# Low halves of an attention factor by negation and adding DMAs, eight f32 tiles in the ring

### Which function is being tuned?

```python
hW = h @ W                                  # per head, 3 heads
hp = (node_adj > 0) @ hW ; hm = (node_adj < 0) @ hW
e_plus = leaky_relu(concat([hp, hm], axis=1) @ a, 0.2)[:, 0]
att = where(edge_adj > 0, e_plus[None, :], -9e15)
att = softmax(att, axis=1)
edge_support = edge_support + (att * edge_adj) @ hW
```

### What was edited?

The ring of f32 tiles has eight places instead of four, in the free half of the first area of the mask, and its tiles no longer hold the factor's column: the columns' halves are made once, by two instructions on VectorE. From unit 10 (counted from 0) on, VectorE negates the high half into the low half's place, a DMA adds that into the f32 tile, and a third DMA casts the sum into the low half's place. VectorE's mask product is a unit ahead of its clamps, and its f32 tiles run up to seven units ahead. From unit 8 on VectorE clamps at least one tile in every unit (it did in six units). The loads of h1 are requested before those of the gate weights and biases.

```diff
...
     PARTS = 3
-    FB = 4
+    FB = 8
     S_COLS = PARTS * H
...
             m16 = sb("m16", [P, T, CW], BF16, back_scope)
-            full = sb("full", [P, FB, Q, F1], F32, back_scope)
-            sb("room", [P, T * (F + 3) + (SLW + 4) * TB - T * CW // 2 - FB * Q * F1 - 2 * CW], F32, back_scope)
+            sb("room", [P, T * (F + 3) + (SLW + 4) * TB - T * CW // 2 - 2 * CW], F32, back_scope)
             est = sb("est", [P, 2, CW], F32, back_scope)
...
         uw = mask[:, 1, :, :].bitcast(BF16)
+        full = mask[:, 0, :, CW:TB].bitcast(F32).rearrange("p (n t) f -> p n t f", t=Q)
         xh = mask[:, 2:4, :, :].rearrange("p c t i -> p (c t i)")[:, 0:T * H * 2 * F1 * 2].bitcast(F16)\
...
-        ACT_TILES = {GU + 2: 3, GU + 5: 3, 2 * GU + 2: 3, 2 * GU + 4: 3, NU - 2: 2, NU - 1: 2}
+        ACT_TILES = {n: 2 if n in (GU + 2, GU + 5, NU - 2, NU - 1) else 3 for n in range(GU, NU)}
...
             return sum(act_tiles(m) for m in range(n))
+        BY_DMA = 10
+        def landed(n, parts):
+            before = sum(3 if m >= BY_DMA else 1 for m in range(2, n) if m % FB == n % FB)
+            return half_in[n % FB], 16 * (before + parts)
+        def part(s, n):
+            return xh[:, s, n // GU, unit_rows(n), 0:F]
         G_R, G_Z, G_H, G_I = 4, 5, 6, 7
...
         half_in = [sem(f"f_half_in{k}") for k in range(FB)]
+        negated = sem("f_negated")
         exps_done, rt_ready, rows_done, nrow_act, nrow_dve = (sem("e_exps_done"), sem("e_rt_ready"), sem("e_rows_done"),
...
+            sp.wait_ge(sums_done, 2)
+            h1_back(1)
+            h1_back(2)
+            sp.wait_ge(h1_stored, 16 * C1)
+            h1_back(C1 - 1)
             for k, weight in enumerate((e_wih_t, e_whh_t)):
...
                 sp.dma_start(wn[k], weight.rearrange("p (g f) -> p g f", f=F)).then_inc(wn_in, 16)
-            sp.wait_ge(sums_done, 2)
-            h1_back(1)
-            h1_back(2)
-            sp.wait_ge(h1_stored, 16 * C1)
-            h1_back(C1 - 1)
             sp.wait_ge(exps_done, 1)
...
             def high_part(n):
-                o, r = divmod(n, GU)
                 pool.wait_ge(full_ready, n + 1)
-                pool.dma_start(xh[:, 0, o, unit_rows(n), :], full[:, n % FB, :, :]).then_inc(half_in[n % FB], 16)
-            for n in range(2, NU):
+                pool.dma_start(part(0, n), full[:, n % FB, :, :]).then_inc(half_in[n % FB], 16)
+            def less_high(n):
+                pool.wait_ge(negated, n - BY_DMA + 1)
+                pool.dma_start(full[:, n % FB, :, :], part(1, n), accum_op=ALU.add).then_inc(half_in[n % FB], 16)
+            def low_cast(n):
+                pool.wait_ge(*landed(n, 2))
+                pool.dma_start(part(1, n), full[:, n % FB, :, :]).then_inc(half_in[n % FB], 16)
+            for n in range(2, BY_DMA):
                 high_part(n)
+            for n in range(BY_DMA, NU + 3):
+                if n < NU:
+                    high_part(n)
+                if BY_DMA <= n - 2 < NU:
+                    less_high(n - 2)
+                if BY_DMA <= n - 3 < NU:
+                    low_cast(n - 3)
...
                 act.wait_ge(full_ready, n + 1)
-                act.activation(xh[:, 0, o, unit_rows(n), :], full[:, n % FB, :, :], ACT.Copy).then_inc(half_ready, 1)
+                act.activation(part(0, n), full[:, n % FB, :, :], ACT.Copy).then_inc(half_ready, 1)
...
             v.tensor_copy(est[:, 1, :], bank[1]).then_inc(est_dve, 1)
-            step.free(v.memset(h1f[:, :, F:F1], 1.0))
-            step.free(v.memset(h1_last[:, F:F1], 1.0))
             for b in range(2):
...
+            def factor_columns():
+                high, low = (xh[:, s, :, :, F] for s in range(2))
+                step(v.tensor_copy(high, g_all))
+                step.free(v.tensor_tensor(low, g_all, high, ALU.subtract))
             def whole_part(n):
...
                     v.wait_ge(h1_stored, 16 * C1)
-                if n >= FB:
+                if n >= FB + BY_DMA:
+                    v.wait_ge(*landed(n - FB, 3))
+                elif n >= FB:
...
                 if u < GU - 1:
-                    v.tensor_tensor(full[:, n % FB, :, :], h1f[:, rows, :],
-                                    g_all[:, o, rows].unsqueeze(2).to_broadcast([P, Q, F1]), ALU.mult).then_inc(full_ready, 1)
+                    v.tensor_tensor(full[:, n % FB, :, :], h1f[:, rows, 0:F],
+                                    g_all[:, o, rows].unsqueeze(2).to_broadcast([P, Q, F]), ALU.mult).then_inc(full_ready, 1)
                     return
                 few = slice(rows.start, rows.stop - 1)
-                step.free(v.tensor_tensor(full[:, n % FB, 0:Q - 1, :], h1f[:, few, :],
-                                          g_all[:, o, few].unsqueeze(2).to_broadcast([P, Q - 1, F1]), ALU.mult))
-                v.tensor_scalar(full[:, n % FB, Q - 1, :], h1_last, g_all[:, o, T - 1:T], None, ALU.mult).then_inc(full_ready, 1)
+                step.free(v.tensor_tensor(full[:, n % FB, 0:Q - 1, :], h1f[:, few, 0:F],
+                                          g_all[:, o, few].unsqueeze(2).to_broadcast([P, Q - 1, F]), ALU.mult))
+                v.tensor_scalar(full[:, n % FB, Q - 1, :], h1_last[:, 0:F], g_all[:, o, T - 1:T], None, ALU.mult)\
+                    .then_inc(full_ready, 1)
...
-                    v.wait_ge(half_in[n % FB], 16 * ((n - 2) // FB + 1))
-                v.tensor_tensor(xh[:, 1, o, unit_rows(n), :], full[:, n % FB, :, :], xh[:, 0, o, unit_rows(n), :],
-                                ALU.subtract).then_inc(low_ready, 1)
+                    v.wait_ge(*landed(n, 1))
+                v.tensor_tensor(part(1, n), full[:, n % FB, :, :], part(0, n), ALU.subtract).then_inc(low_ready, 1)
+            def negate(n):
+                v.wait_ge(*landed(n, 1))
+                v.tensor_scalar(part(1, n), part(0, n), -1.0, None, ALU.mult).then_inc(negated, 1)
...
                         v.tensor_tensor(uw[:, j, :], m16[:, j, :], nrow[:, 0, :], ALU.mult).then_inc(u16_done, 1)
-                        if j == 0:
+                        if j == 1:
                             low_part(0)
-                    whole_part(2)
                     return
...
             whole_part(1)
+            factor_columns()
...
             v.tensor_scalar(rt, rsi, -2048.0, 2048.0 * 255, ALU.mult, ALU.add).then_inc(rt_ready, 1)
+            def scaled_by(n):
+                return min(NU, (3, 4, 5, 7, 9, 11)[n + 1] if n < 5 else n + 7)
+            whole_part(2)
             v.wait_ge(rows_done, 1)
...
             v.wait_ge(nrow_dve, 1)
+            weights(0)
+            weights(1)
             for n in range(NU):
-                weights(n)
-                if n + 3 < NU:
-                    whole_part(n + 3)
+                if 0 < n < NU - 1:
+                    weights(n + 1)
+                if n == 0:
+                    low_part(1)
+                for k in range(scaled_by(n - 1), scaled_by(n)):
+                    whole_part(k)
+                if BY_DMA <= n + 4 < NU:
+                    negate(n + 4)
                 if act_tiles(n) < Q:
                     clamped(n)
-                if n + 1 < NU:
+                if 0 < n < BY_DMA - 1:
                     low_part(n + 1)
...
                     pe.wait_ge(agg_ready, o - 1)
-                pe.wait_ge(low_ready, n + 1)
+                if n < BY_DMA:
+                    pe.wait_ge(low_ready, n + 1)
+                else:
+                    pe.wait_ge(*landed(n, 3))
                 for jt in range(Q):
...
                     if jt < act_tiles(n):
```

### What did one profiled run look like?

How to read it: one execution, slowest core, us unless ns; L and a number is a source line. 1 busy time by engine, 2 the same in 40 slices (tenths; PEclk the granted TensorE clock), 3 DMA queues, 4 the chain that set the end, 5 groups by cost and what they waited for, 6 DMA issues and landing times.

```text
span 371.1 us, 8534 instructions; the slowest of 8 cores (368.1 to 371.1 us)
## 1 busy us (share of the span) xinstructions
PE 360.6 (97%) x3611; PEld 328.5 (89%) x3611; DVE 301.0 (81%) x514; ACT 274.7 (74%) x352; POOL 55.7 (15%) x76
## 2 busy tenths in 40 slices
PE   7999999999999999999999999999999999999976
PEld 6779999999999999899999999999655578697965
DVE  0768778778999777899977899888756889999954
ACT  2578666665888987687996887897444789899843
POOL 1340110102101100210102000000500122112610
DMA  8999999999999899999999999620697823333100
GB/s 217 277 85 81 88 85 113 92 116 91 85 84 101 119 122 134 82 80 87 100 97 174 82 79 86 57 83 32 146 343 177 212 46 59 56 48 59 30 2 29
DMA packets 27206, 38.35 MB, mean 103 GB/s; under 512 B 3712, under 2 KB 16160, under 8 KB 27168
## 3 DMA queue, kind: packets, MB, share of 16 engines
q0 software_dynamic: 16080, 23.88, 66.1%
q1 hardware_dynamic: 10944, 13.79, 13.4%
q10 hardware_dynamic: 144, 0.13, 0.3%
HBM read 78.39 MB, written 2.38 MB: 218 GB/s over the span
## 4 chain that ended last, share of the span: by engine, by line
PE 75%; DVE 13%; issue 7%; DMA 2%; ACT 2%; DVEq 0%; POOL 0%; POOLq 0%
PE banks L1261 58%; PE banks L1283 4%; DVE mask L1066 3%; DVE full L1034 3%; DVE mask L1049 2%; DMA mask<-full 2%; PE banks L1160 2%; PE banks L1168 2%; DVE w L929 2%; PE banks L1175 2%; PE banks L1381 1%; PE banks L1224 1%; PE banks L1296 1%; DVE oe L846 1%; PE banks L1202 1%
## 5 line engine op out<-in xcount | busy, mean ns | idle before, releaser
L1261 PE MATMUL banks<-hx,w 128*128 128x129 f32 x2048 | 232.0, 276 | 1.3 <-DVE w L929 1.1
L1261 PEld LDWEIGHTS banks<-hx,w 128*128 128x128 f32 x2048 | 229.9, 192 | 2.4 <-DVE w L929 1.7
L929 DVE SCALAR_TENSOR_TENSOR w<-rel,scal,mask 128x1024 f32<-128x1024 f32 x127 | 162.9, 1296 | 32.6 <-PE banks L1261 28.1
L619 ACT ACTIVATE rel<-rrow,scal 128x1024 f32<-128x1024 f32 x96 | 117.1, 1235 | 25.9 <-DVE w L929 25.5
L684 ACT ACTIVATE mask<-mask,late 128x512 int16<-128x512 bf16 x88 | 55.1, 712 | 6.6 <-DVE mask L1066 6.4
L1381 PEld LDWEIGHTS banks<-mask 128*128 128x128 bf16 x768 | 44.5, 98 | 9.1 <-issue 5.0
L1381 PE MATMUL banks<-mask 128*128 128x129 f16 x768 | 48.5, 221 | 2.5 <-ACT mask L684 2.4
L619 ACT ACTIVATE rel<-banks,scal 128x1024 f32<-128x1024 f32 x31 | 37.2, 1203 | 14.6 <-DVE w L929 14.5
L450 POOL DMA_DIRECT2D mask<-in_adj_b x29 | 20.7, 723 | 141.6 <-DMA mask<-in_adj_b 141.6
L1066 DVE TENSOR_TENSOR mask<-m,est 128x2048 bf16<-128x2048 bf16 x23 | 29.1, 1266 | 0.0
L494 POOL DMA_DIRECT2D mask<-full x22 | 11.7, 530 | 68.8 <-DVE full L1034 63.1
(11 more groups left out here) (250 smaller groups left out, 266.7 us busy)
## 6 DMA issues: line engine op xcount, KB each, us to landing
mask<-in_adj_b POOLq DMA_DIRECT2D x29, 512.0 KB, 55.7
m<-mask POOLq DMA_DIRECT2D x4, 1024.0 KB, 8.2
mask<-full POOLq DMA_DIRECT2D x22, 129.0 KB, 2.3
xg<-in_x SPq DMA_DIRECT2D x4, 512.0 KB, 10.6
h<-in_x_t SPq DMA_DIRECT2D x3, 512.0 KB, 8.3
xs<-in_x SPq DMA_DIRECT2D x3, 512.0 KB, 9.2
mask<-in_adj_b POOLq DMA_DIRECT2D x6, 256.0 KB, 14.2
rrow<-r_d SPq DMA_DIRECT2D x3, 512.0 KB, 11.8
```

Of the source, the lines that this page charges most:

```text
L619: act.activation(rel[:, k % 2, :], rrow[:, c % 2, :] if c else wide, ACT.Relu, bias=nes[:, j:j + 1], scale=es2[:, j:j + 1]).then_inc(rel_d ...
L929: v.scalar_tensor_tensor(w[:, k % SLW, :], rel[:, k % 2, :], es[:, j:j + 1], mask[:, c, j, :], ALU.add, ALU.mult).then_inc(w_done, 1)
L1261: last = pe.matmul(acc[c % 2][it // PER][:, at:at + F1], w[:, k % SLW, it * P:(it + 1) * P], hx[:, j, 0:F1], start=j == 0 and it % PER == ...
```

### How fast was the old version?

| what | before |
|---|---|
| median of 3 runs | 373.29 us (373.22 to 373.5) |
| the profiled execution: its own time, its span | 372.93 us, 371.1 us |
| cores' spans, granted clock | 368.1 to 371.1 us, 0.999 to 1.0 |
| busy: PE, DVE, ACT, POOL | 97%, 81%, 74%, 15% |
| first matmul of the attention starts | 292.19 us |
| clamp on ScalarE, L684 | x88, 55.1 us busy, 712 ns each |
| mask product of a unit, L1066 | x23, 29.1 us busy, 1266 ns each |
| low half, L1049 | x24, 17.5 us busy, 728 ns each |
| f32 tile, L1034 | x21, 14.3 us busy, 690 ns each |
| high half's DMA, mask<-full | x22, 129.0 KB, 2.3 us from issue to landing |

### What was expected?

TensorE was to bound: from 292.2 us, 42 to 45 us of matmuls plus about 20 of other products end near 356, not 359.53. Of at most 3.5 us, 2 expected, tail unchanged: 371.3 us, range 368.8 to 376.0.

### Did it help?

New time over old: 1.0292, so slower.

The changed kernel takes 384.24 us (median of 4 runs, 382.98 to 385.82), beside 373.25 us for the kernel before (median of 4): a ratio of 1.0292, 95% interval 1.0267 to 1.0316. It is slower by 11.0 us. The profiled execution took 383.98 us, with a span of 382.2 us on its slowest core.

A forecast was written before the change was run, and what follows sets the result against it.

The forecast's parts named there:

- the transfers would fit: DMA engines, fourteen units of three transfers: at 0.84 to 1.1 us each they fill 35 to 46 of 49 us.
- Making tiles seven units ahead: f32 tiles on VectorE: made seven units ahead, given as why the three transfers a unit fit.
- the kind named: Strongest way to lose: an adding transfer costs twice a cast in short pieces, TensorE waits for late halves; slower 0.28.
- a slow chain: Late units' low halves: three transfers need over 3.5 us a unit, and the kernel takes about 377 us.
- TensorE would become the limit and 2 us be gained: Attention units: TensorE is what is left, ending near 356, not 359.53; gain at most 3.5 us, 2 expected.
- 5 us off VectorE for negations: VectorE: fourteen low halves of 736 ns become negations put at 0.3 us, about -5 us.
- 3.6 on it for twelve more clamps: VectorE: twelve more clamped tiles at 0.3 us give +3.6, net about -1.4 us; ScalarE loses about 7 us.
- as put: VectorE's negation, one fp16 source: put at 0.3 us, bounded by the 349 ns clamp of the same width.
- The biases' later request: Smaller risk in unit 0: bias vectors are requested behind the h1 loads, and VectorE waits for them; no size given.
- The tail behind the last unit: After the last attention unit: the tail is unchanged.

### Why was the prediction wrong?

The forecast was 371.3 us, 2 us faster; measured were 384.24 us, 11.0 us slower.

**The main cause is the adding transfer: with it, a unit's three transfers come slower than the units did before.** They take 3.72 us a unit from unit 10 on, where the kernel before needed 2.61 us a unit in the same stretch. With the same number of transfers in the same pieces but a plain overwrite in place of the addition, the kernel took 375.4 us, so the adding alone costs 8.8 us of the 11.0 (8.2 by the two kernels' ratios to the runs of the kernel before beside them). With the low halves subtracted by VectorE in all units it took 374.78. Most of the rest is the twelve clamps that were moved to VectorE, 2.3 us: with them moved back as well the kernel took 372.45 us, level with before. That GpSimd waits 14.7 us for additions before it requests the next transfer is a symptom: requesting the last cast a unit later cut that wait to 3.3 us and left 385.25 us, while an addition's landing time rose from 5.7 to 8.7 us. In the end the whole loss stands there: the last unit's matmuls end at 370.54 us instead of 359.53, and the chain of work that leads there runs from 311.58 to 364.94 us almost alone over transfers and their requests.

**The step that failed: the transfers would fit.** The prediction gave each 0.84 to 1.1 us of the sixteen engines, 35 to 46 us for fourteen units, and held that to fit into 49. The size that was off is that of the addition. Without it a unit's three transfers took at most 3.10 us, 1.03 us each, inside the prediction's bounds, and fourteen units would be 43 us; with it they took 3.72. If the two casts still take 1.03 us each, the addition takes about 1.7 us, an estimate. For the casts the prediction was right about the room but took its figure from packets' times, which are no rate: a cast in pieces of one row has 530 packets of together 1.44 us, where the long-piece cast had 144 of together 0.84, and three transfers of such pieces still passed in 3.10 us. Making tiles seven units ahead does not help against a rate. The first addition is requested at 312.31 us, the last cast at 364.14: 52 us for fourteen units. With seven such units the kernel took 377.95 us.

The Trainium skill's page "DMA: Bandwidth & Descriptors" says in its table "Rules for kernel authors" of an accumulating DMA: "The accumulate reads its destination and writes it later". A second operand to read fits what leaving out the addition gave back here, 8.8 us; no row shows that read by itself. The same page, under "Why small descriptors are slow (HBM only)", says that transfers inside SBUF don't suffer the penalty that small pieces have in HBM. In the kernel's time that agrees: with all casts in one-row pieces and the old split it took 372.45 us, level with before. The packets' times do differ, 1.44 us for a cast against 0.84, and it landed in 2.7 us instead of 2.3.

**The loss was of the kind named, but too small.** The prediction gave a slow chain 377 us at over 3.5 us a unit. The period came out near that, at 3.72 us; the sum behind it didn't. The first addition is requested at 312.31 us, and the profiled execution ended 19.8 us behind the last cast's request. By these marks fourteen units at 3.5 us end at 381 us, not 377. VectorE also stands in order behind the high half's cast (9.4 us of waits before negations), which makes mask products late beside the low halves; what that adds by itself was not measured.

**A second step failed: that TensorE would become the limit and 2 us be gained.** The prediction took 5 us off VectorE for negations (its own rows, 736 ns against 300 for fourteen, give 6.1) and put 3.6 on it for twelve more clamps, a gain only while the negations pay for the clamps. With the negations and three plain transfers a unit, which is as near as a run came to that plan without the cost of adding, the kernel took 375.4 us and not 371.3: VectorE was still busy for 9.8 of every 10 us from 320 to 340 us, and TensorE for 8.1 of the 10 from 330. With the low halves subtracted as before and the new split, the kernel took 374.78 us; with the old split in it, 372.45, a ratio of 0.9995 to before. In these two VectorE was the limit, and twelve clamps on it cost 2.3 us, 0.2 us each.

**What was left of the change gained 0.9 us in the attention and lost it at the start.** With the split restored and VectorE subtracting all low halves, the attention's first-to-last matmul took 64.7 us on each core, where the median before was 65.6. Mask products a unit ahead are the likely reason; the ring and the pieces changed with them, and no run took them apart. But its first product starts 6.4 us after the first matmul of the powers' product on every core, and 5.4 us before the change. VectorE's timeline in the changed kernel shows why:

```profile
288.88 0.37 DVE L1048 CAST mask<-late 128x96 f16<-128x96 f32 x1
289.28 0.58 DVE L1049 TENSOR_TENSOR mask<-late,mask 128x96 f16<-128x96 f32 x1
289.53 0.46 DVE L1145 TENSOR_SCALAR late<-banks 128x128 int32<-128x128 int32 x1
290.02 0.23 DVE L1146 TENSOR_SCALAR xg<-late 128x128 bf16<-128x128 int32 x1
290.17 0.69 DVE L1064 TENSOR_TENSOR mask<-mask,late 128x512 f32<-128x512 f32 x1
290.77 0.68 DVE L1153 CAST est<-banks 128x512 bf16<-128x512 f32 x1
```

The factor's columns (L1048, L1049) stand before the step that the powers' product releases at 288.53 us (L1145), and a third f32 tile (L1064) before the row copy (L1153); the first low half now stands behind two mask tiles, not one. This 1.0 us is read from the traces; no run moved these back by themselves.

**What held.** A negation takes 0.30 us where its record stands clear of others, as put (the mean of the fourteen is 0.40). ScalarE's clamps fell from 88 to 76. The biases' later request cost nothing: VectorE reaches their sum (L1172, 295.77 us) with no idle time before it. The tail behind the last unit is 11.6 us before and 11.7 after.

### What carries over to other kernels?

Before handing an engine's work to DMAs, measure a transfer of the very kind that is meant: here a plain one and an adding one with the same pieces differed by 8.8 us in the kernel's time. Compare the period of a unit's transfers, not a sum of packets' times, with the pace of the engine that sets the end. Tiles made seven units ahead did not help against a rate here. If a queue's wait looks like the cause, request earlier and see whether landing times just grow by as much. Judge work moved between two full engines with the relief it relies on taken away.

### What did the runs show that I had not expected?

An adding DMA costs GpSimd more to issue, 1.35 us against 0.74 for a plain one with as many pieces, and a cast cost it 0.53 us in long pieces. Engines with 154.6% of their span in packets moved 5.01 MB in 30 us, engines with 133.0% only 4.25, and a packet took about 50 ns on average in both: above 100% the share does not say how much more fits, and the adding does not show in a packet's time.

TensorE's clock fell after some of the waits. These windows of the changed kernel give busy time and then the granted clock:

```profile
330.00:335.00 5.00, 2.65 (x41) 2.13 (x38) 3.56 (x6) 1.21 (x2) 3.90 (x4) 1.00 1.36 144
335.00:340.00 5.00, 4.33 (x44) 4.26 (x45) 4.76 (x10) 3.19 (x7) 3.16 (x5) 0.66 1.35 139
340.00:345.00 5.00, 2.82 (x44) 2.29 (x41) 3.14 (x6) 4.03 (x8) 4.27 (x6) 1.00 1.26 145
345.00:350.00 5.00, 4.11 (x35) 4.04 (x36) 3.38 (x8) 2.40 (x4) 3.61 (x4) 0.66 1.28 144
```

After stretches in which TensorE was busy 2.65 and 2.82 of 5 us, the granted clock is 0.66 on average, between its levels of 2.4 and 1.2 GHz; a unit's 32 matmuls at 345.89 us took 3.40 us instead of 1.99. It did not fall each time: from 355 to 360 us TensorE was busy for 3.29 us, and the clock stayed at 1.00 behind it. How much of the 11.0 us this makes was not measured by itself. Without the adding the clock of the profiled core stayed at 1.00 in these stretches.
